# Attention with maxima of the next head pair mixed among the q, k and v products, in a new order on TensorE

**Profiler page.** The page is one execution under the profiler, slowest core; times in us unless marked ns, Lnnn a source line. Parts: engine busy times, 40 slices in busy tenths (PEclk is TensorE's granted clock), DMA queues, the critical chain, the costliest instruction groups (busy, mean ns, idle before and its releaser), DMA issues. The chain is left out here.

```text
span 2307.5 us, 31809 instructions
## 1 busy us (share of the span) xinstructions
PE 1833.3 (79%) x11858; PEld 1000.9 (43%) x11859; DVE 1406.9 (61%) x2665; ACT 978.7 (42%) x1648; POOL 579.3 (25%) x479
## 2 busy tenths in 40 slices
PE   5757996299999699969467989898989977328992
PEld 2324443145555356535334445454545434215661
DVE  8996645787767331267456586777777643636423
ACT  0003214287777320155040565666666850425430
POOL 6970000053333100014010232323333420530003
PEclk9998996589999899869767899999999989559996
DMA  6002100001101342021100000000000011268536
GB/s 257 1 28 73 46 1 0 21 9 34 34 30 34 117 137 69 1 74 42 39 21 1 28 15 8 14 8 15 8 1 1 1 42 35 62 224 277 180 110 227
DMA packets 75095, 134.27 MB, mean 58 GB/s; under 512 B 10582, under 2 KB 42838, under 8 KB 74944
## 3 DMA queue, kind: packets, MB, share of 16 engines
q1 hardware_dynamic: 68960, 105.84, 13.5%
q0 software_dynamic: 5984, 26.39, 3.4%
HBM read 85.37 MB, written 46.83 MB: 57 GB/s over the span
## 5 line engine op out<-in xcount | busy, mean ns | idle before, releaser
L1540 POOL TENSOR_TENSOR a_p_lo<-a_work,a_p_hi 128x832 f16<-128x832 f32 (+3 forms) x110 | 196.4, 1789 | 476.1 <-ACT a_p_hi L1664 476.1
L982 POOL TENSOR_TENSOR x<-g_work,g_p_hi 128x832 f16<-128x832 f32 (+1 forms) x60 | 112.2, 1871 | 478.6 <-ACT g_p_hi L977 478.6
L1710 DVE TENSOR_REDUCE a_maxima<-bank 128x1 f32<-128x418 f32 x360 | 198.0, 587 | 31.9 <-PE bank L1795 27.4
L1655 ACT ACTIVATE a_work<-bank 128x416 f32<-128x416 f32 (+2 forms) x360 | 165.8, 513 | 54.5 <-PE bank L1817 53.5
L1664 ACT ACTIVATE a_p_hi<-a_work 128x832 f16<-128x832 f32 (+2 forms) x180 | 161.6, 898 | 5.2
L74 PE MATMUL bank<-g_p_hi,h_hi 128*128 128x416 f16 (+1 forms) x480 | 163.6, 341 | 0.0
L76 PE MATMUL bank<-g_p_hi,h_lo 128*128 128x416 f16 (+1 forms) x480 | 163.1, 340 | 0.0
L75 PE MATMUL bank<-x,h_hi 128*128 128x416 f16 (+1 forms) x480 | 163.0, 340 | 0.0
L1795 PE MATMUL bank<-a_k,a_q 128*128 128x418 f16 x360 | 121.2, 366 | 46.6 <-DVE a_maxima L1710 33.0
L381 POOL TENSOR_SCALAR e_one_src<-e_iota,e_table 125x128 f16<-125x128 f16 x192 | 136.7, 730 | 18.4 <-DVE e_table L445 18.4
L570 PE MATMUL bank<-e_one_key,e_one_src 125*128 125x240 f16 x640 | 102.5, 271 | 37.6 <-DVE e_one_src L469 29.2
(11 more groups left out here) (334 smaller groups left out, 4792.6 us busy)
## 6 DMA issues: line engine op xcount, KB each, us to landing
x_w<-in_L_ffn_W SPq DMA_DIRECT2D x48, 384.0 KB, 4.1
slot_rows<-e_zeros SPq DMA_DIRECT2D x1, 10368.0 KB, 38.1
x_row<-slot_rows SPq DMA_DIRECT2D x27, 384.0 KB, 3.7
slot_out<-x_y SPq DMA_DIRECT2D x27, 384.0 KB, 2.5
x<-in_x SPq DMA_DIRECT2D x2, 3456.0 KB
qkv_w<-in_L_ffn_Wqkv SPq DMA_DIRECT2D x18, 384.0 KB, 3.4
w<-in_L_gnn_W SPq DMA_DIRECT2D x4, 1536.0 KB, 6.7
w<-in_L_gnn_W SPq DMA_DIRECT2D x16, 384.0 KB, 5.8
```

The costliest lines, as they stand in the source:

```text
L982: pool.tensor_tensor(self.lo[:, u % 2, k:k + 2, 0:w], work, self.hi[:, u % 2, k:k + 2, 0:w], ALU.subtract).then_inc(self.lo_ready, 1)
L1540: eng.tensor_tensor(p_lo[0:r, n % RING, :, 0:w], work[0:r, n % RING, :, 0:w], p_hi[0:r, n % RING, :, 0:w], ALU.subtract).then_inc(lo_ready ...
L1655: ins = act.activation(work[0:r, n % RING, hd, 0:w], s.ps[2 * (n % 2) + hd][0:r, 0:w], ACT.Exp, scale=scale)
L1710: ins = dve.tensor_reduce(maxima[0:rows(t), hd * NT + t, g:g + 1], bank[0:rows(t), 0:BLOCKS[g][1]], AX.X, ALU.max)
```

**Timings so far.**

| What | Value |
|---|---|
| time, median of 3 runs | 2306.51 us (2302.76 to 2307.52) |
| profiled execution: its own time | 2309.6 us |
| profiled execution: span in the trace | 2307.5 us |
| TensorE (PE) busy over the span | 1833.3 us (79%) |
| VectorE (DVE) busy | 1406.9 us (61%) |
| ScalarE (ACT) busy | 978.7 us (42%) |
| GpSimd (POOL) busy | 579.3 us (25%) |
| first maximum product to first score | 1218.4 to about 1276 us |
| five pairs whose slots carry jobs | about 1276 to 1787 us |
| last pair, without jobs | about 1787 to 1871 us |

**Task.**

```python
def _attention(x, Wqkv, Wproj):
    B, T, D = x.shape                                    # 1, 1250, 768
    qkv = (x @ Wqkv).reshape(B, T, 3, H, HD)             # H = 12, HD = 64
    q, k, v = (qkv[:, :, 0], qkv[:, :, 1], qkv[:, :, 2])
    scores = jnp.einsum('bqhd,bkhd->bhqk', q, k) * jnp.float32(HD) ** (-0.5)
    attn = jax.nn.softmax(scores, axis=-1)
    out = jnp.einsum('bhqk,bkhd->bqhd', attn, v).reshape(B, T, D)
    return out @ Wproj
```

**Modification.** The q, k and v products ("heavy" jobs) get fixed slots, 0 to 20, with the maxima from slot 3 on, two in a slot that has a heavy job (and in the last one) and three in the others. The maxima go by key range first, then by query tile, then by head, and the key ranges are 512, 512 and 226 wide in place of 418, 416 and 416. TensorE does a slot's first job ahead of the next slot's scores, the middle ones between scores and values, the last behind the values. The loads of later weights and the division of splits between VectorE and GpSimd move along.

```diff
-    todo = [[("qk", m, g)] for m in range(2) for g in range(3)]
-    QK_JOBS = len(todo)
-    maxima_jobs = [("max", hd, t, g) for hd in range(2) for t in range(NT) for g in range(3)]
-    MAX_SLOTS = SLOTS - QK_JOBS - 4
-    V_AT = (1, 3, 5, 7, 9)
-    for n in range(MAX_SLOTS):
-        count = -(-len(maxima_jobs) // (MAX_SLOTS - n))
-        todo.append([maxima_jobs.pop(0) for _ in range(count)])
-        if n in V_AT:
-            todo[-1].insert(0, ("v", 2, V_AT.index(n)))
+    maxima_jobs = [("max", hd, t, g) for g in range(3) for t in range(NT) for hd in range(2)]
+    heavy = {0: ("qk", 0, 0), 1: ("qk", 1, 0), 2: ("v", 2, 0), 4: ("qk", 0, 1), 7: ("qk", 0, 2), 9: ("qk", 1, 1),
+             10: ("v", 2, 1), 13: ("qk", 1, 2), 14: ("v", 2, 2), 17: ("v", 2, 3), 20: ("v", 2, 4)}
+    MAX_FROM, MAX_TO = 3, SLOTS - 4
+    todo = []
+    for n in range(MAX_TO):
+        count = 0
+        if n >= MAX_FROM:
+            count = 2 if n in heavy or n >= MAX_TO - 1 else 3
+        todo.append(([heavy[n]] if n in heavy else []) + maxima_jobs[0:count])
+        del maxima_jobs[0:count]
...
-    SPLIT_SLOTS = {9: 0, 13: 1, 19: 2}
+    SPLIT_SLOTS = {9: 0, 15: 1, 22: 2}
...
-            return r % 4 != 0 if QK_JOBS <= r < QK_JOBS + MAX_SLOTS else r % 3 == 2
+            return r % 4 != 0 if MAX_FROM <= r < MAX_TO else r % 3 == 2
...
-                    at, w = BLOCKS[g]
-                    if n == QK_JOBS:
-
-                        pe.wait_ge(job_dve, i * JOBS + QK_JOBS)
+                    at, w = g * 512, min(512, N - g * 512)
+                    if hd == 0:
+
+                        pe.wait_ge(job_dve, i * JOBS + 1 + max(jobs.index(("qk", 0, t // 4)), jobs.index(("qk", 1, g))))
...
+                todo_now = plan[n % SLOTS] if i + 1 < PAIRS else []
+                for j in todo_now[0:1]:
+                    job(i + 1, j)
                 if n + 1 < PAIRS * SLOTS:
                     scores(n + 1)
-
-                todo_now = plan[n % SLOTS] if i + 1 < PAIRS else []
-                for j in todo_now[0:2]:
+                for j in todo_now[1:-1]:
                     job(i + 1, j)
                 if n >= 2:
                     values(n - 2)
-                for j in todo_now[2:]:
+                for j in todo_now[1:][-1:]:
                     job(i + 1, j)
```

More of the change, by code:

```diff
@@ L1451, in attend @@
     scale = float(HD) ** -0.5
-    todo = [[("qk", m, g)] for m in range(2) for g in range(3)]
-    QK_JOBS = len(todo)
-    maxima_jobs = [("max", hd, t, g) for hd in range(2) for t in range(NT) for g in range(3)]
-    MAX_SLOTS = SLOTS - QK_JOBS - 4
     V_TILES = 2
-    V_AT = (1, 3, 5, 7, 9)
-    for n in range(MAX_SLOTS):
-        count = -(-len(maxima_jobs) // (MAX_SLOTS - n))
-        todo.append([maxima_jobs.pop(0) for _ in range(count)])
-        if n in V_AT:
-            todo[-1].insert(0, ("v", 2, V_AT.index(n)))
+    maxima_jobs = [("max", hd, t, g) for g in range(3) for t in range(NT) for hd in range(2)]
[9 more added lines that the diff above has]
+        del maxima_jobs[0:count]
+    assert not maxima_jobs
     todo += [[], [("row", 0)], [("row", 1), ("row", 2)], []]
@@ L1468, in attend @@
     LAST_MAX = max(n for n, job in enumerate(jobs) if job[0] == "max")
-    LAST_V = max(n for n, job in enumerate(jobs) if job[0] == "v")
+    LAST_OF = [max(n for n, job in enumerate(jobs) if job[0:2] == kind) for kind in (("qk", 0), ("qk", 1), ("v", 2))]
     act_jobs = [n for n, job in enumerate(jobs) if job[0] != "max"]
-    SPLIT_SLOTS = {9: 0, 13: 1, 19: 2}
+    SPLIT_SLOTS = {9: 0, 15: 1, 22: 2}
     RING = 4
@@ L1611, in split @@
                 if i >= 1:
-                    act.wait_ge(job_product, (i - 1) * JOBS + (QK_JOBS if m < 2 else LAST_V + 1))
+                    act.wait_ge(job_product, (i - 1) * JOBS + LAST_OF[m] + 1)
                 act.activation(w_hi[:, m, :, :], w32[:, n % 2, :, :], ACT.Copy, scale=WSCALE).then_inc(w_hi_ready, 1)
@@ L1709, in job @@
                     dve.wait_ge(job_product, i * JOBS + n + 1)
-                    ins = dve.tensor_reduce(maxima[0:rows(t), hd * NT + t, g:g + 1], bank[0:rows(t), 0:BLOCKS[g][1]],
+                    ins = dve.tensor_reduce(maxima[0:rows(t), hd * NT + t, g:g + 1], bank[0:rows(t), 0:min(512, N - g * 512)],
                                             AX.X, ALU.max)
```

**After the run.** The kernel now needs 2.3% more time.

With the change the kernel takes 2359.14 us (median of 4 runs, 2357.25 to 2362.49) against 2306.49 us: a ratio of 1.0231, 95% interval 1.0214 to 1.0247, 52.6 us slower. The profiled execution has a span of 2360.7 us.

What follows compares the result with a forecast made beforehand. TensorE was taken to set the pace in the five pairs with jobs; 20 to 30 us new wait against 10 to 20 us gain was put at about 5 us more, plus about 8 us before the first slot: 2317 us, range 2293 to 2334.

Steps and rivals of the forecast that it cites:

- The new wait behind q and k products: Five pairs with jobs: a slot's second maximum waits for the product's bank, four slots a pair, costing 20 to 30 us.
- The gain of 10 to 20 us from maxima no longer stuck behind VectorE's long operations: Five pairs: slot 13's reciprocal and slot 9's weight split fall behind heavy products, winning part of about 28 us.
- The time ahead of the first slot: Before the first slot: four 512-column q and k products stand alone among maxima, nothing fills their waits; about 8 us cost.
- about 5 us more: Five pairs with jobs: the forecast's net of 20 to 30 us new wait against 10 to 20 us gain.

Runs made afterwards that it cites:

- the best: Kernel before, v products two each to slots 13 and 23, one to slot 20, weight splits moved, one maximum in 13 and 23: 2277.35 us, 0.9880.

**Why the forecast had the direction right and the size wrong.**

The forecast was 2317 us, slower by about 10 us; the kernel takes 2359 us, slower by 53. The main cause is that the change puts maximum products behind q and k products within a slot: TensorE's waits on q and k rise from 2.5 to 29.1 us, and with the maxima taken out of just those four slots the changed kernel took 2327.4 us, 32 us less.

- **The new wait behind q and k products: right in size, in part by luck, its reason only half right.** The forecast priced it at 20 to 30 us, 1 to 1.5 us in each of four slots, by the time that a product's bank is held; the waits rose by 26.6 us. But the four slots waited 1.39, 0.30, 1.39 and 2.74 us, and 1.54 us of the last came from GpSimd, which the forecast did not have (below). Nor is the bank what holds TensorE. Giving it back ahead of the two float16 copies left the time as it was (2363.2 us), with the waits moved from q and k to the reductions behind them; leaving those copies out from the third pair on took the time to 2337.0 us. It is VectorE's queue: idle for 4.78 us while TensorE makes a product of 512 columns and ScalarE copies it, and full afterwards while TensorE waits. That a third bank would fill the idle time was not tried.
- **The gain of 10 to 20 us from maxima no longer stuck behind VectorE's long operations: this is the step that failed.** The wait went from 28.3 up to 31.1 us. The forecast placed the gain at the reciprocal of slot 13 and the weight split of slot 9, and there the trace of the kernel before has next to nothing to win. Up to the end of slot 9 no maximum waited for a reduction at all, and the reciprocal of slot 13 already ran under a v product and cost TensorE 0.43 us. The longest wait of a pair, 2.42 us in each of the five, stood behind the reciprocal of slot 23. (The rows show slots 13 and 23 of the first pair in the kernel before: start us, us, engine, line, operation; L74 is the v product's first matmul, in brackets TensorE's idle time.)

```profile
1332.98 0.22 PE L74 MATMUL bank<-a_w_hi,fxt_hi 128*128 128x128 f16 x1
1332.99 2.75 DVE L1568 RECIPROCAL a_inverse<-a_inverse 128x418 f32<-128x418 f32 x1
...
1336.76 0.35 PE L1795 MATMUL bank<-a_k,a_q 128*128 128x416 f16 x1 [0.43 <-DVE a_v_lo L1703]
```

```profile
1365.42 2.74 DVE L1568 RECIPROCAL a_inverse<-a_inverse 128x416 f32<-128x416 f32 x1
...
1369.36 0.35 PE L1795 MATMUL bank<-a_k,a_q 128*128 128x416 f16 x1 [2.42 <-DVE a_maxima L1710]
```

- **What came in place of that gain.** The change left the reciprocal of slot 23 among maxima and put a weight split right ahead of it: 3.25 us in the four pairs that have this split and 2.18 us in the fifth, which has none (with the split two slots later the time fell by 6.0 us). The reciprocal of slot 3, before in a slot with a k product and no maxima, now has maxima behind it, a wait of 1.60 us in four pairs. And in slot 13 the k product's own work on VectorE now stands behind the reciprocal: 1.20 us even without GpSimd in the way. Only the weight split of slot 13, moved to slot 15, held TensorE less than before, 1.01 us in place of 1.60. That the gain was there to be had was shown the other way: in the kernel before, with the v products, whose results no maximum needs, in pairs over the reciprocals of slots 13 and 23, no more than one maximum behind them, and the weight splits moved, the wait fell to 7.3 us and the time from 2303.8 to 2277.4 us.
- **TensorE's new order, which the forecast gave no price.** Alone in the kernel before it cost 13 us (2321.8 against 2308.4 us, 1.0060, interval 1.0042 to 1.0079): the row jobs, now ahead of the scores, wait 5.7 us for the last steps of the maxima (0.3 before), and maxima wait 6.5 us behind v products (2.2 before). Taken out of the changed kernel it gave back 18.5 us.
- **GpSimd beside a VectorE copy, also without a price.** A 0.22 us copy of k took 1.76 us in slot 13, since GpSimd had begun its own 1.76 us operation 0.08 us earlier. With that one operation on VectorE TensorE's wait there fell from 2.74 to 1.20 us and the changed kernel took 2348.4 us, 10.8 us less.
- **The clock, without a price too.** TensorE pauses more often, and the loop's granted clock is 0.96 in place of 0.98: about 12 us on top of the 36.3 us of waits, against 46.9 us that the loop grew. This share was read from the trace, not tried by itself; the time at the lower level fell in every kernel whose waits fell, from 45 us with the change to 5 in the best.
- **The time ahead of the first slot:** forecast as 8 us, and the first score came 4.9 us later.
- **The sum.** At the middle of their ranges the forecast's terms (25 us of new wait less 15 us of gain, and 8 us ahead of the first slot) come to 18 us, so that its "about 5 us more" for the loop and its 2317 us do not follow from them; 2324 us would. Of the 34 us from there to the measured time the gain that did not come is about 18, the other waits, most of them of the new order, about 7 and the clock about 11; the other two terms were 2 too low and 3 too high.

The two largest parts undone together, no maxima behind q and k products and the old order, leave 2316.6 us, 0.5% over the kernel before. That rest shows as 4.4 us more waiting on a_maxima and 4.7 us more on q; which of the parts left over (slots, order of the maxima, key ranges, splits) makes it was not tried singly. The key ranges of 512, 512 and 226 alone made the kernel before faster, 2295.9 us (0.9965, interval 0.9951 to 0.9979), but slowed the kernel with the v products over the reciprocals from 2277.4 to 2287.6 us, so what they do within the changed slots stays open.

**What to carry to other kernels.**

When two engines share a side line through two banks, a long product does not balance the load just by standing among short ones: the second engine runs dry under it and is late behind it. Put a long product where the second engine has long work of its own that nobody waits for, and let little follow it that needs that engine; here that made the kernel before 1.2% faster. Look first in the trace of before which long operation the waits stand behind: the one that the change set out to cover was covered already. And a wait that vanishes from one line of the list has to be looked for in the others: total the waits, as the bank given back early shows.

**What the runs showed of the hardware.**

- A VectorE copy of 64x256 float16 took 0.22 us by itself and 1.76 us when GpSimd's operation of 1.76 us had begun just ahead of it; over the whole run the mean of the 256-wide k copies was 862 ns with the change and 221 ns both before and with the one GpSimd operation moved.
- In the loop TensorE stood at the lower of its two clock levels (1.2 GHz) for 19 us before, 45 us after and 5 us in the fastest kernel. Behind the start of the loop these were short stretches, each of which began in a wait of TensorE or within 1.5 us behind it: before, at four of the five waits of 2.42 us; after, at all nine waits of 2.74 to 3.25 us and at two of those of 1.39 us, but at none of the four of 1.60 us. In all, 36 us more waiting came with about 12 us lost to the clock, a third on top.
